# Narrower key windows in ALiBi attention, by batch, with routed experts woven in

## What was changed

`REACH`, ten reaches for all batches, becomes `REACHES`, eleven for batch 0 and eleven smaller ones for batches 1 to 3. The windows, the cuts and all places that are counted in columns follow. The guard's limits are made for each of the two, with a margin of 28 in place of 32. A matmul into `O` that has no block of its group in the window is left out, and `start` and `stop` go to the first and last key tile that touches a group. Expert tiles stand 8,000 columns apart at least, in place of 10,000. The gathers of `mix` have a ring of eight pairs, in place of four, and the two of a pair have places of their own. The constants of the later batches are stored one piece a head, the loads for the guard come in head 17, and the values of head n+1 are staged in the middle of head n.

```diff
--- before.py
+++ after.py
@@ -48,10 +48,11 @@
 GROUP = 4
 ROUTE_FROM, SIDE_FROM = 8, 8
 PREFIX_TURNS, LIST_TURN, LISTED_AFTER, TILES_AFTER = (31, 36), 61, 136, 16
-FF_SIDES = (("turn", 0, 4), ("gate", 1, 1), ("down", 0, 5))
+FF_SIDES = (("turn", 0, 3), ("gate", 1, 1), ("down", 0, 4))
 FF_PARTS = {"turn": ("turn", 0), "take": ("turn", 1), "gate": ("gate", 0), "up": ("gate", 0), "tanh": ("gate", 3), "hid": ("gate", 4),
             "down": ("down", 0), "y": ("down", 1)}
-MIX_FROM, MIX_TO = 334, 393
+MIX_FROM, MIX_TO = 335, 395
+PAIRS_AHEAD = 8
 BIAS = 1 + 3 * HD
 STEEP = 3
 XS = 2.0 ** 11
@@ -67,8 +68,10 @@
 SLOPE_AT, POS_AT = 2.0 ** 15, 2.0 ** 5
 SHIFT_AT_Q, SHIFT_AT_K = 2.0 ** 8, 2.0 ** 12
 HALF = 64
-REACH = (128, 192, 256, 256, 320, 448, 576, 832, 1152, 1600)
-UNDER = 32.0
+REACHES = ((128, 192, 256, 256, 320, 384, 576, 768, 1088, 1536, 1792),
+           (64, 64, 128, 128, 192, 256, 384, 512, 768, 1088, 1472))
+LIMITED = len(REACHES[0])
+UNDER = 28.0
 SUMS = HD + 1
 
 
@@ -92,12 +95,17 @@
     return parts
 
 
+def reach_of(n):
+
+    return REACHES[0 if n < H else 1][n % H]
+
+
 def window(n, kt):
 
-    h = n % H
-    if h >= len(REACH):
+    if n % H >= LIMITED:
         return 0, S
-    return max(0, kt * P - REACH[h]), min(S, kt * P + P + REACH[h])
+    reach = reach_of(n)
+    return max(0, kt * P - reach), min(S, kt * P + P + reach)
 
 
 def cuts(lo, hi, kt):
@@ -137,8 +145,8 @@
 
     chunks, steps, at = [], [], {}
     for n in range(BH):
-        limited = n % H < len(REACH)
-        pairs = limited and 2 * REACH[n % H] + P <= TB
+        limited = n % H < LIMITED
+        pairs = limited and 2 * reach_of(n) + P <= TB
         for kt in range(0, KT, 2 if pairs else 1):
             kts = (kt, kt + 1) if pairs else (kt,)
             if pairs:
@@ -162,7 +170,7 @@
 
 def block_of(n):
 
-    return HALF if n % H < len(REACH) else TB
+    return HALF if n % H < LIMITED else TB
 
 
 def ring_slots():
@@ -219,11 +227,12 @@
     turn[BIAS:BIAS + RB] = turn[HALF + BIAS:HALF + BIAS + RB] = -1.0
     head_sum = np.zeros((P, DC, VW), np.float32)
     head_sum[:, :, 0:H] = head_of
-    limit = np.full((H, KT, KT), 2.0 ** 42, np.float32)
+    limit = np.full((H, len(REACHES), KT, KT), 2.0 ** 42, np.float32)
     tiles_off = np.abs(np.arange(KT)[:, None] - np.arange(KT)[None])
-    for h, reach in enumerate(REACH):
+    for m, h in itertools.product(range(len(REACHES)), range(LIMITED)):
+        reach = REACHES[m][h]
         away = np.maximum(reach + 1, (tiles_off - 1) * P + 1)
-        limit[h] = np.where(tiles_off * P > reach, slope[h] * away - UNDER - 1, limit[h])
+        limit[h, m] = np.where(tiles_off * P > reach, slope[h] * away - UNDER - 1, limit[h, m])
     as_bf16 = lambda a: (np.ascontiguousarray(a).view(np.uint32) >> 16).astype(np.uint16)
     return {
         "q_rows": as_bf16(q_rows).reshape(H * RS, S),
@@ -503,7 +512,8 @@
                     store_parts(j, (2, 3))
                     store_rest(j)
                     if j == 1:
-                        store_constants(sp, a, keep, 0, const_in)
+                        for k in range(3):
+                            store_constant(sp, a, keep, 0, k, const_in)
                     load_ahead(j)
                     for e in range(E):
                         if j == min(NBLK - E + e, NBLK - 3):
@@ -959,12 +969,12 @@
     at.end()
 
 
-def store_constants(engine, a, keep, b, sem):
+def store_constant(engine, a, keep, b, n, sem):
+    rows = slice(b * H, (b + 1) * H)
     q_stack = keep["q_stack"].rearrange("(n r) s -> n r s", r=HALF)
     k_stack = keep["k_stack"].rearrange("(n r) s -> n r s", r=HALF)
-    engine.dma_start(q_stack[b * H:(b + 1) * H, BIAS:HALF, :], a["q_const"]).then_inc(sem, 16)
-    engine.dma_start(k_stack[b * H:(b + 1) * H, BIAS:HALF, :], a["k_const"]).then_inc(sem, 16)
-    engine.dma_start(k_stack[b * H:(b + 1) * H, 0, :], a["k_shift"]).then_inc(sem, 16)
+    dst, src = ((q_stack[rows, BIAS:HALF, :], a["q_const"]), (k_stack[rows, BIAS:HALF, :], a["k_const"]), (k_stack[rows, 0, :], a["k_shift"]))[n]
+    engine.dma_start(dst, src).then_inc(sem, 16)
 
 
 def load_head(engine, keep, n):
@@ -993,6 +1003,8 @@
     LAST_STEP = [max(i for i, s in enumerate(STEPS) if s.head == n) for n in range(BH)]
     READ_AT = [None, *(STEPS[CHUNKS[FIRST_CHUNK[n]].step].chunks[-1] for n in range(1, BH))]
     assert all(last % 2 == 1 for last in LAST_STEP)
+    touches = lambda n, g, k: any(x % BPB == g for x in range(window(n, k)[0] // block_of(n), window(n, k)[1] // block_of(n)))
+    TOUCHED = [[[pick(k for k in range(KT) if touches(n, g, k)) for pick in (min, max)] for g in range(BPB)] for n in range(BH)]
 
 
     ENDS = [*itertools.accumulate(c.width for c in CHUNKS)]
@@ -1021,12 +1033,12 @@
             ready = next(ENDS[st.chunks[0]] for s, st in enumerate(STEPS) if s % 2 == side and ENDS[st.chunks[0]] >= ready + apart * 1000)
             FF_AT[i][part] = ENDS.index(ready)
     FF_TILES = {part: {FF_AT[i][where] + later: i for i in range(TILES_IN)} for part, (where, later) in FF_PARTS.items()}
-    assert 100 * ENDS[FF_AT[-1]["down"] + 1] < (MIX_FROM - 4) * BATCH
+    assert 100 * ENDS[FF_AT[-1]["down"] + 1] < (MIX_FROM - PAIRS_AHEAD) * BATCH
     MIX_FIRST, MIX_GAP = MIX_FROM * BATCH // 100, (MIX_TO - MIX_FROM) * BATCH // 100 // (NBLK * TT)
     ff_due = lambda part, c: [FF_TILES[part][c]] if c in FF_TILES[part] else []
     mix_due = lambda c: fresh(MIX_FIRST, MIX_GAP, NBLK * TT, c)
     chunk_at = lambda columns: next(c for c, end in enumerate(ENDS) if end >= columns) + 1
-    fetch_at = lambda t: chunk_at(MIX_FIRST + (t - 4) * MIX_GAP)
+    fetch_at = lambda t, n: chunk_at(MIX_FIRST + (t - PAIRS_AHEAD) * MIX_GAP + n * MIX_GAP // 2)
     gate_all = keep["gate_all"]
     NT = NBLK * TT
     GROUPS = 2 * NT // GROUP
@@ -1042,8 +1054,8 @@
         out = keep["out"]
         sums, recip, recip_parts = keep["sums_in"], keep["recip"], keep["recip_parts"]
         least, most = keep["least"], keep["most"]
-        limit = keep["o"][0:H, 3, 1, 0:KT * KT].rearrange("p (i k) -> p i k", k=KT)
-        pair = keep["o"][0:H, 3, 1, KT * KT:KT * KT + 3 * B * KT].rearrange("p (n b t) -> p n b t", n=3, b=B)
+        limit = keep["o"][0:H, 3, 1, 0:len(REACHES) * KT * KT].rearrange("p (m i k) -> p m i k", i=KT, k=KT)
+        pair = keep["o"][0:H, 3, 0, 0:3 * B * KT].rearrange("p (n b t) -> p n b t", n=3, b=B)
         room, product, square = (keep["o"][0:H, n].rearrange("p c n -> p (c n)").rearrange("p (b i k) -> p b i k", b=B, k=KT) for n in range(3))
         within = keep["within"]
         SC = r.ps("SC", [P, SLOTS, 2 * TB])
@@ -1052,7 +1064,7 @@
         row_of = r.sb("row_of", [P, 2, TILES_IN], I32)
         halve = r.sb("halve", [P, 2])
         early = keep["x"][:].rearrange("p u t d -> p (u t d)")
-        fetched = early[:, 0:8 * D].rearrange("p (n k d) -> p n k d", k=2, d=D)
+        fetched = early[:, 0:2 * PAIRS_AHEAD * D].rearrange("p (n k d) -> p n k d", k=2, d=D)
         lanes = r.sb("lanes", [P, P], F16)
         places = r.sb("places", [P, 2 * TILES_IN], F16)
         tile_of = r.sb("tile_of", [P, NT])
@@ -1122,7 +1134,7 @@
         xT_high = r.sem("xT_high")
         ff_tanh, ff_half, ff_hid, ff_down, ff_y = r.sem("ff_tanh"), r.sem("ff_half"), r.sem("ff_hid"), r.sem("ff_down"), r.sem("ff_y")
         ys_out = [r.sem(f"ys_out{n}") for n in range(2)]
-        mix_in = [r.sem(f"mix_in{n}") for n in range(4)]
+        mix_in = [r.sem(f"mix_in{n}") for n in range(PAIRS_AHEAD)]
         half_mixed, mixed = r.sem("half_mixed"), r.sem("mixed")
         route_loaded, marked, prefixed = r.sem("route_loaded"), r.sem("marked"), r.sem("prefixed")
         totals_out = r.sem("totals_out")
@@ -1160,9 +1172,13 @@
                     sp.dma_start(dst, src).then_inc(route_loaded, 16)
 
                 sp.dma_start(keep["stats"], keep["stat"][0:3 * VW].rearrange("p j t -> p (j t)")).then_inc(peaks_out, 16)
-                sp.wait_ge(peaks_out, 16)
-                for n in range(3):
-                    sp.dma_start(pair[:, n].rearrange("p b t -> p (b t)"), keep["stats"][n * VW:n * VW + H, :]).then_inc(peaks_in, 16)
+
+                def load_pair():
+                    sp.wait_ge(peaks_out, 16)
+                    sp.wait_ge(routed, 1)
+                    for n in range(3):
+                        sp.dma_start(pair[:, n].rearrange("p b t -> p (b t)"), keep["stats"][n * VW:n * VW + H, :]).then_inc(peaks_in, 16)
+
                 for n in range(BH):
                     b, h = divmod(n, H)
                     if n >= 1:
@@ -1172,16 +1188,18 @@
                         load_sums(b - 1)
                     if b > 0 and h == SIDE_FROM + 1:
                         store_recips(b - 1)
-                    if b == 0 and h in (3, 5, 7):
-                        store_constants(sp, a, keep, (h - 1) // 2, const_in)
                     if n + 2 == H:
                         sp.wait_ge(const_in, 48 * (B - 1))
+                    if n == H + 1:
```

(29 more changed lines are left out.)

## The program it belongs to

```python
x = L0_attn_x                                   # (4, 2048, 256) float32
xn = _layernorm(x)
# attention: 16 heads of 16, distance bias (ALiBi)
slopes = 2.0 ** (8.0 * arange(0, -H, -1) / H)   # 1, 0.707, 0.5, ... 0.0015 at head 15
qkv = xn @ W_qkv.T + b_qkv
scores = einsum('bhqd,bhkd->bhqk', q, k) / sqrt(16)
probs = softmax(scores - slopes[:, None, None] * abs(pos[None, :] - pos[:, None]))
s = einsum('bhqk,bhkd->bhqd', probs, v).reshape(B, S, D) @ W_out.T + b_out
# experts: top 2 of 8, inner size 128, and one shared expert, on the same xn
g = silu(routed(xn) + shared(xn))
return x + s * g
```

## The kernel as it stood

| | |
|---|---|
| median of 3 | 1948.37 us |
| profiled execution | 1937.48 us, span 1935.9 us |
| PE, PEld busy | 1691.7 us (87%), 753.0 us (39%) |
| ACT busy | 1557.0 us (80%) |
| DVE, POOL busy | 1032.3 us (53%), 503.2 us (26%) |
| mean granted TensorE clock | 0.974 |
| first and last copy of `O` at a head's end | 287.5 us, 1846.6 us |

### Profiler output for the unedited kernel

One profiled execution on the slowest core, in us unless ns is written; L12 is line 12 of the kernel. 1 busy time (PEld: TensorE's weight loads), 2 busy tenths in 40 slices (PEclk: granted clock), 3 DMA queues, 4 the chain that ended last, 5 costly groups with the idle time before them and its releaser, 6 DMA issues. The chain is left out here.

```text
span 1935.9 us, 41325 instructions
## 1 busy us (share of the span) xinstructions
PE 1691.7 (87%) x15821; PEld 753.0 (39%) x15822; DVE 1032.3 (53%) x2701; ACT 1557.0 (80%) x1956; POOL 503.2 (26%) x501
## 2 busy tenths in 40 slices
PE   5899986899899999999999999999999876777787
PEld 3455653333233454333334543333335321111155
DVE  7778757998343464543434644433446333334267
ACT  4877866899899788898997788988977986778831
POOL 1322310000233222222322222232231034455224
PEclk9999998999999999999999999999999998899899
DMA  6768755431434464434344644343356343334485
GB/s 211 255 199 266 247 166 139 123 97 33 115 104 124 117 171 128 111 99 130 103 108 123 171 130 113 108 128 95 105 123 156 80 111 85 93 108 112 134 275 187
DMA packets 197483, 265.37 MB, mean 137 GB/s; under 512 B 87425, under 2 KB 154433, under 8 KB 197025
## 3 DMA queue, kind: packets, MB, share of 16 engines
q1 hardware_dynamic: 164256, 171.39, 31.9%
q0 software_dynamic: 24576, 82.86, 14.0%
q10 hardware_dynamic: 8448, 8.39, 1.3%
HBM read 180.22 MB, written 90.46 MB: 140 GB/s over the span
## 5 line engine op out<-in xcount | busy, mean ns | idle before, releaser
L1373 ACT ACTIVATE probs_att<-SC_att 128x1024 f32<-128x1024 f32 (+10 forms) x1568 | 1314.6, 935 | 194.1 <-PE SC_att L1260 137.2
L1284 PE MATMUL O_att<-probs_att,V_att 128*32 128x512 f32 (+7 forms) x8192 | 735.4, 470 | 31.5 <-issue 12.4
L1400 DVE TENSOR_TENSOR probs_att<-probs_att,decay 128x128 f32<-128x128 f32 x1024 | 281.4, 290 | 560.4 <-ACT probs_att L1373 531.2
L1260 PE MATMUL SC_att<-Q,K_turned_att 64*128 64x512 f16 (+7 forms) x2100 | 374.5, 322 | 116.3 <-ACT probs_att L1373 102.5
L1260 PE MATMUL SC_att<-Q,K 64*128 64x512 f16 (+7 forms) x1968 | 347.3, 313 | 17.5 <-ACT probs_att L1373 7.8
L1284 PEld LDWEIGHTS O_att<-probs_att,V_att 128*32 128x32 f32 x8192 | 226.4, 111 | 315.1 <-issue 259.1
L1260 PEld LDWEIGHTS SC_att<-Q,K_turned_att 64*128 64x128 f16 x2100 | 116.1, 94 | 429.3 <-ACT probs_att L1373 301.5
L1216 POOL DMA_DIRECT2D ys<-ys_att x72 | 55.0, 764 | 610.5 <-DVE ys_att L1452 610.5
L1260 PEld LDWEIGHTS SC_att<-Q,K 64*128 64x128 f16 (+1 forms) x1968 | 119.0, 95 | 173.5 <-ACT probs_att L1373 116.6
L1224 POOL DMA_INDIRECT x<-ys,place x128 | 123.4, 964 | 178.6 <-ACT probs_att L1373 137.6
L1211 POOL DMA_INDIRECT x<-xn,row_of_att x144 | 136.5, 948 | 118.6 <-PE F_att L1314 93.9
(11 more groups left out here) (187 smaller groups left out, 1492.8 us busy)
## 6 DMA issues: line engine op xcount, KB each, us to landing
K<-k_stack SPq DMA_DIRECT2D x128, 256.0 KB
Q<-q_stack SPq DMA_DIRECT2D x128, 256.0 KB
ys<-ys_att POOLq DMA_DIRECT2D x72, 256.0 KB
x<-in_x SPq DMA_DIRECT2D x24, 512.0 KB, 6.5
k_stack<-inverse SPq DMA_DIRECT2D x96, 128.0 KB
q_stack<-inverse SPq DMA_DIRECT2D x96, 128.0 KB
xn<-x_tok SPq DMA_DIRECT2D x16, 512.0 KB, 6.6
values<-v_block_tok SPq DMA_DIRECT2D x16, 512.0 KB, 5.5
```

Of the source, the lines that this page charges most:

```text
L1260: mm = pe.matmul(SC[:, c % SLOTS, at:at + x1 - x0], K[par][side or 0][rows, k * P:(k + 1) * P], Q[par][rows, x0:x1], start=True, stop=True)
L1284: mm = pe.matmul(O[VW * g:VW * (g + 1), col:col + width * len(mine)], V[par][:, k, :], spans[:, j0:j0 + BPB * (len(mine) - 1) + 1:BPB, :], ...
L1373: nc.scalar.activation(probs[home][:, side + chunk.base:side + chunk.base + chunk.width], SC[:, c % SLOTS, start:start + chunk.width], ACT ...
L1400: v.tensor_tensor(diag, diag, decay[:, chunk.head % H, :], ALU.mult).then_inc(faded, 1)
```

## A guess before measuring

Attention, costed by score columns, was taken to be on the path from end to end. Terms of 115 us for columns, minus 15 for narrow heads, plus 5 for pacing made about 105 us less: 1843 us, range 1815 to 1872.

## Timing with the edit

The edit saved 4.1% of the run time.

The changed kernel took 1866.15 us (median of 9, 1861.03 to 1874.77), the kernel before 1945.87 us (median of 10, with new runs). The ratio is 0.9592, 95% interval 0.9572 to 0.9611: 80 us less by the medians, 79 by the ratio.

What follows compares the result with a forecast made beforehand.

Steps and rivals of the forecast that it cites:

- its two terms: Whole kernel: 115 us less for removed columns with 15 off for narrow heads, and 5 us less for pacing the gathers.
- The columns with their discount: Attention, nearly all in batches 1 to 3: 140,544 fewer columns save 115 us, less 15 us for narrow heads.
- the small parts: Last stretch: only pacing the gathers was counted, 5 us less; no other small part had a term.
- The count of columns: Attention in all batches: 1,413,120 score columns become 1,272,576, 140,544 fewer, nearly all in batches 1 to 3.
- the lower price of the prediction: TensorE's own attention work: 0.74 us per thousand columns, the low end of 0.74 to 0.93 us.
- The discount for narrow heads: Narrow heads cannot shrink in proportion, given each head's fixed loads, short matmuls and fades: 5 us a batch off, 15 in all.
- the paced gathers: Last stretch, ScalarE's waits beside the gathers: pacing may give back 5 to 10 us, counted as 5.

## Review

### Why the prediction held, and why its two terms did not

The time was inside the range (1866 us, 1815 to 1872 forecast) and on the right side. The sum was 1843 us, 23 us too low, and its parts were further off than the sum. The columns with their discount were counted at 100 us and gave 49; the small parts were counted at 5 us and gave 30. Two errors of opposite sign met, and that the time fell inside the range was luck in part: with 49 us for the columns and the 5 us that were counted for the small parts it would have been some 1894 us, above the range.

1. **The count of columns was right; their price held in the middle heads only.** The prediction priced all 140.5 thousand removed columns at 0.74 to 0.93 us a thousand, 115 us, and took 15 us off for narrow heads: 100 us. With the old reaches put back and all the rest of the change kept, the kernel took 1911.8 us, ratio 0.985; the full change is at 0.959. So the columns gave about 49 us, 0.35 us a thousand. Between the traces of these two kernels, heads 6 to 10 of batches 1 to 3 lost 73.0 thousand columns and 54.2 us, 0.74 us a thousand, the lower price of the prediction: in batches 1 and 2 TensorE is busy there for over 90% of the time. The step that failed is to take this price for every column, and to put at nothing what the moved work costs in the last heads. The next three points are on where it failed.

2. **The discount for narrow heads was the mis-sized term.** The prediction said that a head of 3,968 columns cannot shrink in proportion, and took 5 us a batch off. Heads 0 to 5 of batches 1 to 3 lost 63.4 thousand columns, 52 us at the 0.82 us a thousand that were counted, and shrank by 14 us against the old reaches: a discount of 38 us was due, in place of 15. With batch 0's reaches in these heads, 58.8 thousand columns more, the kernel took 1858.1 us, ratio 0.957 against 0.959, the intervals overlapping. So taking these columns out brought nothing in the end. Between the two traces the narrower heads are 17 us shorter and the later heads of batches 1 to 3 are 22 us longer, which goes with the moved work (point 4).

3. **A narrow head is held by the queue too, not by its columns alone.** Each head puts eight stores and five loads through one queue, 8.5 us of issue, and TensorE then waits for Q: in the first six heads of batches 1 to 3 the waits of its matmuls for Q went from none before the change to 20.3 us. In batch 1 TensorE's busy time in them fell from 68 to 53 us while the stretch fell only from 74 to 69. With the eight stores of a narrow head made two (its weighted values went elsewhere), 4 us less of issue and 131 KB more of traffic a head, these waits fell to 9.2 us and the time by 1.0%, to 1845.0 us. So the stores in the queue are a cause, and shown. That it is their issue and not their small pieces in the DMA engines is argued, from the engines' busy share: it rose, from 0.66 to 0.77 in these heads of batch 1, so the engines were not relieved. And it isn't the only cause: 77 us of issue were taken out in all and 11 to 18 us came back, and TensorE's own work in these heads is still 51 to 54 us of 59 to 65.

4. **Woven work is counted in columns, so it moves when they go.** The expert tiles stand a fixed count of columns apart, 11 to 12 thousand in the traces with the closer spacing. Fewer columns in batches 1 and 2 are fewer places: 54 tiles are finished there in place of 61 with the old reaches, and 7 are left for batch 3, where none was (the kernel before had 5 there). The mixing follows them and is squeezed as well: its places are a share of all columns, 2,982 columns apart in place of 3,312, so the last five heads of the last batch, with not a column less, hold 49 pairs in place of 44, and took 193.4 us in place of 174.4. The run with wider narrow heads lies between: 47 pairs there, and 184.3 us. TensorE's clock is lower in these heads too (0.96, 0.93 and 0.89 with 44, 47 and 49 pairs), and its busy time in them rose from 130.5 to 141.2 us. This is read from three traces that agree; no run moves the mixing alone.

5. **The small parts were worth six times what was counted for them.** The prediction gave 5 us to the paced gathers and nothing to the rest. Together they gave 30 us (1.5%). Room for eight gathered pairs of rows in place of four (the ring), with the two gathers of a pair at places of their own: 0.43% with the old reaches and 0.7% with the new, 8 to 13 us, at the upper end of the 5 to 10 us that the prediction named or above it; in both pairs of runs the intervals only just clear each other. The constants stored one a head: 4 to 6 us by the times, inside the noise, of which 2.4 us are seen in one head. What is left, the closer tiles, the values staged earlier and the guard's loads put off: about 16 us (ratio 0.992 with only these). Its trace beside that of the kernel before: batch 0 is 8 us shorter, nearly half of it in head 4, where VectorE's wait of 6.2 us for V is gone. Batches 1 and 2 are 11 us longer, with more tiles in them, and the first six heads of batch 3, then without tiles, 11 us shorter. The remaining 13 us are in heads 6 to 15 of the last batch, in which the gathers lie at other places. What exactly is better there stays open.

6. **ScalarE's waits beside the gathers are real, their cause is open.** While rows are gathered ScalarE stops for up to 6.4 us with nothing that another engine owes it. With the ring of four these stops came to 34.4, 34.6, 26.8 and 22.5 us, with the ring of eight to 20.1, 13.3 and 18.8, but to 30.7 in the run with two stores, which has the ring of eight as well. So the ring's gain is measured and this road to it is not shown. The Trainium skill (Runtime: NRT & Kernel Launch, Instruction fetch mechanics) says that each engine's instructions come in blocks of 16 KiB by a DMA queue of its own, and that the cost is mostly hidden. A fetch held up by gathers might look like this. The profile of the changed kernel does have 127 packets of 16 KB in an instruction queue; in one of its stalls one such transfer lies in the window, and in five stalls of the kernel before none does, which speaks against it without settling it.

The main cause of the measured gain is then: about 49 us from fewer columns and 30 us from the order in which gathers, constants, values and tiles are woven in. Where the 49 us lie is seen between the traces with the old reaches and with the new ones: in batches 1 to 3 heads 6 to 10 are 54 us shorter (433.0 to 378.8), heads 0 to 5 only 14 us (218.4 to 204.2), and heads 11 to 15 are 21 us longer (516.2 to 537.0).

### What to carry to other kernels

Price removed work by the stretch in which it lies: ask there how near the next wait stands, and count the fixed cost per stage (here 13 issues in one queue, 8.5 us a head) as a floor, not as a small discount. When other work is placed by a count of the work that is removed, draw up anew where it lands, for what was hidden in one stretch may come back in the last. And a change of many parts is worth one run with its headline undone: here the small parts had over a third of the gain.

### What the runs showed of the hardware

A store's issue time went by the shape of its transfer and not by its bytes: with pieces of 512 columns 0.31 us (16 rows) and 0.27 us (one row), with the same bytes in pieces of 64 columns 0.60 and 0.66 us. The Trainium skill (DMA: Bandwidth & Descriptors, Issuing engines are not separate DMA queues) says that the sequencer's time to start a transfer is usually small relative to the transfer. Here it was not: the eight stores of a narrow head, 139 KB, took 5.3 us to issue, while their some 550 packets of 256 bytes come to 0.6 us of the 16 DMA engines' time in the trace. Over the kernel, 1% of the time came back with 4 us of it less a head.

A stop of one engine costs TensorE its clock as well. Windows of 2 us of the changed kernel, around a stop of ScalarE in the mixing stretch (PE, PEld, DVE, ACT, POOL busy, then granted clock, DMA, GB/s):

```profile
1631.00:1633.00 2.00, 2.00 (x20) 0.37 (x12) 1.17 (x3) 1.99 (x3) 1.60 (x2) 1.00 0.36 96
1633.00:1635.00 2.00, 0.43 (x4) 0.10 (x2) 1.17 (x3) 0.00 (x0) 1.39 (x3) 1.00 0.31 109
1635.00:1637.00 2.00, 0.00 (x0) 0.00 (x0) 0.00 (x0) 0.00 (x0) 1.70 (x2) 1.00 0.44 127
1637.00:1639.00 2.00, 0.06 (x2) 0.06 (x2) 0.00 (x0) 1.14 (x2) 0.04 (x1) 0.69 0.24 70
1639.00:1641.00 2.00, 2.00 (x10) 0.44 (x14) 1.16 (x4) 2.00 (x3) 1.27 (x1) 0.50 0.00 0
...
1643.00:1645.00 2.00, 1.73 (x14) 0.63 (x10) 0.23 (x1) 1.29 (x2) 0.47 (x1) 0.61 0.42 121
```

TensorE is nearly idle from 1633 to 1639 us; the granted clock then falls to 0.50, that is 1.2 GHz, and TensorE works 2.00 of the 2 us at it. In the first six heads of batch 1 the mean clock fell from 1.00 to 0.88 by the change, and it was 0.94 with two stores a head.
